# Attention with the values stationary in eight 64x32 tiles and the results turned back

**Profile.** One profiled execution on the slowest core, in us unless ns is written; L12 is line 12 of the kernel. 1 busy time (PEld: TensorE's weight loads), 2 busy tenths in 40 slices (PEclk: granted clock), 3 DMA queues, 4 the chain that ended last, 5 costly groups with the idle time before them and its releaser, 6 DMA issues. The chain is left out here.

```text
span 2333.3 us, 40339 instructions
## 1 busy us (share of the span) xinstructions
PE 2171.5 (93%) x15221; PEld 1855.4 (80%) x15221; DVE 1453.1 (62%) x3169; ACT 872.9 (37%) x1245; POOL 361.6 (15%) x347
## 2 busy tenths in 40 slices
PE   6999998638999769999998999999999999999998
PEld 4888887427898747777777888888888888888887
DVE  6888887785555368777776854545545555544444
ACT  2555554124555235555454322222222222222222
POOL 3111110106776411111112100000000000000000
PEclk9999999858999979999999999999999999999999
DMA  3121211104544312112213100000000000000000
GB/s 98 55 72 63 81 63 46 30 3 132 108 102 77 37 37 73 63 54 72 81 64 127 37 15 14 28 28 28 28 28 28 1 28 28 28 28 28 28 10 10
DMA packets 109098, 114.00 MB, mean 49 GB/s; under 512 B 16064, under 2 KB 97728, under 8 KB 108992
## 3 DMA queue, kind: packets, MB, share of 16 engines
q1 hardware_dynamic: 96704, 95.44, 12.8%
q0 software_dynamic: 12288, 17.05, 4.5%
HBM read 61.87 MB, written 50.59 MB: 48 GB/s over the span
## 5 line engine op out<-in xcount | busy, mean ns | idle before, releaser
L2224 DVE TENSOR_TENSOR zmix_hid<-zmix_act_gate,psum 128x1024 f32<-128x1024 f32 x128 | 156.3, 1221 | 378.6 <-issue 350.8
L2180 ACT ACTIVATE zmix_hid_hi<-zmix_hid 128x1024 fp32r<-128x1024 f32 x128 | 135.6, 1059 | 393.6 <-PE psum L144 232.5
L2172 ACT ACTIVATE zmix_act_gate<-psum 128x1024 f32<-128x1024 f32 x128 | 131.4, 1027 | 377.4 <-PE psum L144 377.3
L752 PE MATMUL psum<-att_v_cur,att_probs 128*128 128x96 f32 x2048 | 247.9, 277 | 3.1 <-ACT att_probs L911 3.1
L752 PEld LDWEIGHTS psum<-att_v_cur,att_probs 128*128 128x128 f32 x2048 | 238.1, 192 | 10.9 <-ACT att_probs L911 4.0
L2229 DVE TENSOR_TENSOR zmix_hid_lo<-zmix_hid,zmix_hid_hi 128x1024 fp32r<-128x1024 f32 x128 | 157.8, 1233 | 134.9 <-ACT zmix_hid_hi L2180 133.9
L142 PE MATMUL psum<-zmix_wd_hi,zmix_hid_hi 128*128 128x256 f32 x768 | 217.3, 283 | 2.2 <-DVE zmix_acc L2215 1.9
L143 PE MATMUL psum<-zmix_wd_lo,zmix_hid_hi 128*128 128x256 f32 x768 | 217.2, 283 | 0.0
L144 PE MATMUL psum<-zmix_wd_hi,zmix_hid_lo 128*128 128x256 f32 x768 | 217.1, 283 | 0.0
L2215 DVE SCALAR_TENSOR_TENSOR zmix_acc<-psum,opened_weight,zmix_acc 128x256 f32<-128x256 f32 x512 | 211.7, 476 | 1.6 <-PE psum L144 1.6
L911 ACT ACTIVATE att_probs<-psum 128x512 f32<-128x512 f32 x256 | 132.2, 604 | 144.4 <-PE psum L731 73.7
(11 more groups left out here) (395 smaller groups left out, 5445.2 us busy)
## 6 DMA issues: line engine op xcount, KB each, us to landing
x<-att_x_new SPq DMA_DIRECT2D x32, 512.0 KB, 2.9
att_x_in<-in_x SPq DMA_DIRECT2D x16, 512.0 KB, 3.8
rows<-att_normed_new SPq DMA_DIRECT2D x16, 512.0 KB, 3.0
att_x_in<-x SPq DMA_DIRECT2D x16, 512.0 KB, 3.8
turned<-att_newT SPq DMA_DIRECT2D x16, 512.0 KB, 2.8
zmix_acc<-x SPq DMA_DIRECT2D x16, 512.0 KB, 4.1
out_x<-zmix_acc SPq DMA_DIRECT2D x16, 512.0 KB, 3.2
moe_wd<-in_w_down SPq DMA_DIRECT2D x8, 768.0 KB
```

The lines of the kernel that those rows point to most:

```text
L752: m = pe.matmul(psum[:, 6 + t % 2, cols], probs[:, j, t * P:(t + 1) * P], v_cur[:, p, cols], start=True, stop=True)
L2172: act.activation(act_gate[:, :, :], psum[:, 0:2, :], ACT.Silu).then_inc(gate_out, 1)
L2180: act.activation(hid_hi[:, e % 2, :, :], hid[:, :, :], ACT.Copy).then_inc(hi_made, 1)
L2224: dve.tensor_tensor(hid[:, :, :], act_gate[:, :, :], psum[:, 2:4, :], ALU.mult).then_inc(up_out, 1)
```

**Starting point.**

- time, median of 3: 2336.3 us (2335.57 to 2337.42)
- the profiled execution: 2335.41 us, span 2333.3 us
- TensorE busy: 2171.5 us (93%)
- VectorE busy: 1453.1 us (62%)
- ScalarE busy: 872.9 us (37%)
- GpSimd busy: 361.6 us (15%)
- mean granted clock of TensorE: 0.968 of full speed

**Reference program.**

```python
def xattn(q, k, v, ...):                      # k = v = ctx of the batch
    Q, K, V = heads(q @ Wq + bq), heads(k @ Wk + bk), heads(v @ Wv + bv)
    s = einsum('bhqd,bhkd->bhqk', Q, K) / sqrt(16)
    s = where(mask, s, -1e8)                  # masks in the second layer only
    o = einsum('bhqk,bhkd->bhqd', softmax(s, -1), V)
    return merge(o) @ Wo + bo

x = x + xattn(layernorm(x), ctx, ctx, ...)
x = x + experts_0(layernorm(x), ...)          # router logits: layernorm(x) @ Wr
x = x + xattn(layernorm(x), ctx, ctx, ..., mask, pad)
x = x + experts_1(layernorm(x), ...)
```

**Change tried.** The values are now the stationary operand (64 keys x 32 columns: 16 of the head, one of ones, the rest zeros) and the exponentials the moving one, 512 columns at once. Four pairs of heads go into four column tiles and the two heads of a pair into two row tiles, so each half of the heads (`r`) is eight 64x32 tiles that write banks 6 and 7. ScalarE copies both banks to SBUF, TensorE turns them back in sixteen transposes per batch, and VectorE divides once per half of the heads instead of once per tile of rows. The rows of Wo are put into the resulting order on the host. The turning of new rows, the router and the logits of b - 1 move to b - 2, with a rest behind the loop. The maxima are reduced two tiles at a time, and their copy moves from VectorE to ScalarE.

```diff
-            def weighted_values(b, p, t):
-                if t == 0:
-                    pe.wait_ge(exp_done, done(NP, b, NP - 1))
+            def weighted_values(b, p, r):
+                pe.wait_ge(exp_done, done(NP, b, (r + 1) * PAIR_ROWS))
+                if r == 0:
                     pe.wait_ge(v_ready, b + 1)
                     after(pe, x_ready, done(KC, b, 0))
...
-                for j in range(NP):
-                    if t == 0 and j == NP - 1:
-                        pe.wait_ge(exp_done, done(NP, b, NP))
-                    cols = slice(j * 2 * VW, j * 2 * VW + PE_COLS)
-                    m = pe.matmul(psum[:, 6 + t % 2, cols], probs[:, j, t * P:(t + 1) * P], v_cur[:, p, cols],
-                                  start=True, stop=True)
+                else:
+                    pe.wait_ge(av_copied, done(2 * KC, b, 2))
+                pe.sem_inc(av_begun, 1)
+                for a in range(2):
+                    keys = slice(a * SK, (a + 1) * SK)
+                    for q in range(PAIR_ROWS):
+                        j = r * PAIR_ROWS + q
+                        m = pe.matmul(psum[q * SLOT:(q + 1) * SLOT, 6 + a, :], v_cur[keys, p, j, :], probs[keys, j, :], start=True, stop=True)
                 m.then_inc(av_made, 1)
 
+            def turn_values(b, r):
+                if r == 0:
+                    pe.wait_ge(av_copied, done(2 * KC, b, 2 * KC))
+                elif there(b + 1):
+                    pe.wait_ge(q_lo, done(KC, b + 1, KC))
+                else:
+                    pe.wait_ge(a_lo, done(KC, b, 0))
+                for a in range(2):
+                    for t in range(TT):
+                        m = pe.transpose(psum[:, 6 * (1 - r) + t // 2, (t % 2 * 2 + a) * P:(t % 2 * 2 + a + 1) * P], av_raw[:, r, a, t * P:(t + 1) * P], ident[:, :])
+                m.then_inc(av_turned, 1)
...
                 scores(b, p, 1)
+                weighted_values(b, p, 0)
                 if nxt:
                     queries(b + 1, 1 - p)
-                for t in range(TT):
-                    weighted_values(b, p, t)
-                    if t == 2 and there(b - 1):
...
-                        turn_new(b - 1, 1 - p)
-                    if nxt and t % 2 == 0:
-                        maxima(b + 1, 1 - p, t // 2)
-                if there(b - 1):
-                    route(b - 1, 1 - p)
+                    maxima(b + 1, 1 - p, 0)
+                weighted_values(b, p, 1)
+                turn_values(b, 0)
+                turn_values(b, 1)
+                if nxt:
+                    maxima(b + 1, 1 - p, 1)
+                if there(b - 2):
+                    pe.wait_ge(av_taken, done(KC, b, 1))
+                    turn_new(b - 2, p, 6)
                 turn_attention(b)
-                if there(b - 1):
-                    turn_logits(b - 1)
+                if there(b - 2):
+                    route(b - 2, p, 6)
                 if nxt:
                     turn_maxima(b + 1)
+                if there(b - 2):
+                    turn_logits(b - 2, 6)
...
             def close(n):
+                turn_new(n - 2, 0, 4)
                 outputs(n - 1)
+                route(n - 2, 0, 4)
                 if opening:
                     opening["gate_up"](pe)
+                turn_logits(n - 2, 4)
...
+            def values_copy(b, r):
+                act.wait_ge(av_made, done(KC, b, r + 1))
+                after(act, a_turned, b)
+                after(act, lg_turned, b - 2)
+                for a in range(2):
+                    act.activation(av_raw[:, r, a, :], psum[:, 6 + a, :], ACT.Copy).then_inc(av_copied, 1)
+
+            def maxima_copy(b):
+                act.wait_ge(max_turned, b + 1)
+                after(act, st_made, done(NP, b, 0))
+                act.activation(maxT[:, :], psum[:, 7, :], ACT.Copy).then_inc(max_ready, 1)
...
-                exps(b, range(0, 4))
+                exps(b, range(0, 2))
                 if there(b + 1):
                     input_hi(b + 1, 1 - p)
+                exps(b, range(2, 4))
...
                 exps(b, range(4, 8))
                 if there(b + 1):
-                    queries_hi(b + 1, 1 - p)
+                    queries_hi(b + 1, 1 - p, 0)
+                values_copy(b, 0)
+                if there(b + 1):
+                    queries_hi(b + 1, 1 - p, 1)
+                values_copy(b, 1)
...
+                if there(b + 2):
+                    input_norm(b + 2, p)
                 if there(b - 1):
                     new_norm(b - 1, 1 - p, half + p - 1)
...
-                if there(b - 1):
-                    new_copy(b - 1, 1 - p)
-                    logits_rows(b - 1)
+                if there(b - 2):
+                    new_copy(b - 2, p, half - 1, 6)
                 attention_hi(b)
+                if there(b - 2):
+                    logits_rows(b - 2, 6)
+                if there(b + 1):
+                    maxima_copy(b + 1)
...
-            def normalise(b, t):
-                if t == 0:
+            def normalise(b, r):
+                if r == 0:
                     after(dve, a_turned, b)
-                dve.wait_ge(av_made, done(TT, b, t + 1))
-                av = psum[:, 6 + t % 2, 0:H * VW].rearrange("p (h c) -> p h c", c=VW)
-                dve.reciprocal(recip[:, t, :], av[:, :, DH]).then_inc(av_recip, 1)
...
+                dve.wait_ge(av_turned, done(KC, b, r + 1))
+                av = psum[:, 6 * (1 - r):6 * (1 - r) + 2, :].rearrange("p k (n c) -> p (k n) c", c=SLOT)
+                dve.reciprocal(recip[:, r, :], av[:, :, DH]).then_inc(av_recip, 1)
...
```

More of the change, by code:

```diff
@@ L89, in sem, with layernorm_stats @@
         return self.const["sems"].take(f"{self.phase}_{name}")
-def layernorm_stats(dve, xs, parts, stats, mv, rstd, tmp, sem, start, passed, before=(), between=None):
+def layernorm_stats(dve, xs, parts, stats, mv, rstd, tmp, sem, start, passed, before=()):
     n = 0
@@ L124, in layernorm_stats @@
     for k in range(NEWTON):
-        if k == 1 and between:
-            between()
         dve.wait_ge(sem, start + n)
@@ L266, in clear @@
         pool.wait_ge(v_cleared, 1)
[L267 to L270, removed]
+        pool.memset(kv["v"][:, :, :, DH:DH + 1], 1.0).then_inc(v_cleared, 1)
+        pool.wait_ge(v_cleared, 2)
     def turn_context(pe):
@@ L360, in values_out @@
         if b == 0:
-            dve.wait_ge(v_cleared, 3)
+            dve.wait_ge(v_cleared, 2)
         dve.wait_ge(v_made, b + 1)
@@ L366, in values_out @@
             bias = bv[rows, :].rearrange("p (j a c) -> p j a c", a=2, c=DH)[:, :, a, :]
-            dve.tensor_tensor(kv["v"][rows, b, :, a * VW:a * VW + DH], heads, bias, ALU.add).then_inc(v_out, 1)
+            dve.tensor_tensor(kv["v"][rows, b, :, 0:DH], heads, bias, ALU.add).then_inc(v_out, 1)
     return dict(load=load, clear=clear, turn_context=turn_context, keys=keys, values=values, context_out=context_out,
@@ L487, in attention @@
         kb_hi, kb_lo = sc.sb("kb_hi", [P, 2, KC, 2, SK], F32R), sc.sb("kb_lo", [P, 2, KC, 2, SK], F32R)
-        v_cur = sc.sb("v_cur", [P, 2, (NP - 1) * 2 * VW + PE_COLS])
+        v_cur = sc.sb("v_cur", [P, 2, NP, SLOT])
         s_max = sc.sb("s_max", [P, TT, PAIR_ROWS, ROWS])
         maxT = sc.sb("maxT", [P, S], F32R)
-        by_row = sc.sb("by_row", [P, P])
         probs = sc.sb("probs", [P, NP, S])
-        recip = sc.sb("recip", [P, TT, H])
-        att = sc.sb("att", [P, TT, D])
+        av_raw = sc.sb("av_raw", [P, KC, 2, S])
+        by_row = av_raw[:, 1, 1, 0:P]
+        recip = sc.sb("recip", [P, KC, NT // 2])
+        att = av_raw[:, :, 0, :].rearrange("p c (t d) -> p c t d", d=P)
         aT_hi, aT_lo = sc.sb("aT_hi", [P, KC, S], F32R), sc.sb("aT_lo", [P, KC, S], F32R)
@@ L503, in attention @@
         x_loaded = [sc.sem(f"x_loaded{p}") for p in range(2)]
-        stored = [sc.sem(f"stored{p}") for p in range(2)]
+        stored, kept = [sc.sem(f"stored{p}") for p in range(2)], [sc.sem(f"kept{p}") for p in range(2)]
         ln = sc.sem("ln")
@@ L516, in attention @@
         st_made, exp_done = sc.sem("st_made"), sc.sem("exp_done")
-        av_made, av_recip, av_taken = sc.sem("av_made"), sc.sem("av_recip"), sc.sem("av_taken")
+        av_made, av_copied, av_turned = sc.sem("av_made"), sc.sem("av_copied"), sc.sem("av_turned")
+        av_recip, av_taken = sc.sem("av_recip"), sc.sem("av_taken")
+        av_begun = sc.sem("av_begun")
         a_turned, a_hi, a_lo = sc.sem("a_turned"), sc.sem("a_hi"), sc.sem("a_lo")
@@ L530, in batches @@
         def batches(eng, body, close=None):
[L532 to L536, removed]
+            for b in range(2):
+                body(b, b, 0)
+            with eng.Fori(1, B // 2 - 2) as r:
+                for p in range(2):
+                    body(r * 2 + p, p, r)
+            for b in range(B - 4, B):
                 body(b, b % 2, b // 2)
@@ L578, in store_normed @@
```

(151 more changed lines are left out.)

46 lines of the change are left out of this document (10 added, 36 removed).

**Predicted.** TensorE was taken to set the pace in the attention stages; 3.9 us less per batch, minus 0.8 for the chain, over some 29 batches gives 90 us, less about 6 for the router: 2336.3 - 84 = 2252 us, range 2210 to 2292.

**After the run.** Change in run time: -3.3%.

The changed kernel takes 2261.36 us (median of 4 runs, 2258.6 to 2264.34) against 2335.94 us of the kernel before in the same session: ratio 0.9674, 95% interval 0.9662 to 0.9686, 74.6 us less. The forecast was 2252 us, range 2210 to 2292 us.

A forecast was written before the change was run, and what follows sets the result against it.

The forecast's parts named there:

- overlap seen for four column tiles: Router's sixteen 128-column instructions took 0.64 us, eight full-width turns 1.09; eight tiles together should make the values product 1.9 us.
- 3.9 us less on TensorE: Per attention batch: old values product 7.7 us removed, sixteen turns 1.9 and new product 1.9 us added.
- the new chain: Serial exponentials, raw copies, turns, division, turned rows, next maxima over ScalarE and VectorE; takes back about 0.8 of 3.9 us.
- 3.1 us per batch over 29 batches: Attention loops: gain left after the chain's 0.8 us, over some 29 full batches, 90 us in all.
- the router's rest behind the loop: Router work that now falls into each layer's end, claimed to cost about 6 us of the gain.
- The strongest way to the other side: 64x32 tiles overlap only two at a time: product 7.5 us, 1.7 us more per batch, 2390 us; slower 0.10.
- 0.47 us for one alone: New values product: one float32 matmul of 512 columns, from 256 columns coming every 0.24 us.

**Why the prediction was right, and where its terms were off.**

**The main cause.** The time fell because the product with the values became short on TensorE, the engine that sets the pace of both attention loops. Per batch, 64 instructions with 128x96 results, which took about 7.7 us (32 of them 3.81 us), became 32 instructions of 512 columns in eight 64x32 tiles, which take two times 1.09 us. Sixteen turns, 1.97 us together, came on top, so TensorE's busy time fell from 21.32 to 17.69 us per batch in the first layer and from 24.11 to 20.58 us in the second. That this rests on all eight tiles was tried: with the same instructions in four 128x32 tiles, each result then summing over both heads of a pair, each group took 1.92 us instead of 1.09 us, and the kernel 2301.7 us instead of 2261.4 us. So 40.3 us of the gain hang on eight tiles instead of four. The other 33.5 us stay with four tiles and were not split further; there too the product and the turns, two times 1.92 us and 1.97 us, are shorter than 7.7 us. The Trainium skill lists 64x32 as a configuration of eight tiles that work independently ("TensorEngine Tiling (Array Packing)", Tiling Modes); the two group times here, 1.92 and 1.09 us, agree.

**The forecast that overlap seen for four column tiles would hold for eight tiles.** Right. The forecast put the product at 1.9 us; it takes 2.18 us, likely since each of the two groups has its own start and end, which was not shown apart. These 0.28 us, far more than the turns (forecast 1.9, measured 1.97 us), are where the forecast of 3.9 us less on TensorE became 3.6 us. Behind the first group the next full-width weight load sat idle for 0.84 us with no engine named as releaser, and started at 253.11 us, when the group's matmuls ended (252.09 us and 1.09 us more). The Trainium skill says that a change of tiling mode drains TensorE (same page, Key Properties); the trace agrees with it.

**The forecast that the new chain gives back 0.8 us per batch.** This term was mis-sized in the second layer. TensorE's idle time grew by 0.79 us in the first layer (1.01 to 1.80 us), as forecast, but by 1.13 us in the second (0.48 to 1.61 us), where TensorE had been tighter and so had less waiting to lose: afterwards it idles nearly as long in both. The place was named only in general. Most of it is one wait: the turns need the raw copies, ScalarE can start the second pair only when the second product ends, and TensorE has nothing else in its program there, so it idles for about 1.25 us of every batch. With two more copies put ahead of the second pair the wait became 2.23 us and the kernel 42.9 us slower, a part of it through TensorE's clock (last section). ScalarE was busy for only 15.1 of 19.5 us in a batch, and that share told nothing of this chain. The Trainium skill warns that with tiling the copying out of PSUM can become the bottleneck (same page, PSUM Bottleneck); the wait of 1.25 us for the copies points the same way, though TensorE, busy for 17.69 of 19.49 us, still sets the pace.

**The forecast of 3.1 us per batch over 29 batches.** The fifteen steps from batch to batch in the first layer gave 42.9 us, 2.86 each, those of the second 36.3 us, 2.42 each: 79.2 us over thirty steps where the forecast had 90 over 29 batches. The mean step is 2.64 us instead of 3.1 us. By the batches shown, about two thirds of that miss lie in TensorE's work, mainly the product, and one third in the idle time of the second layer.

**The forecast that the router's rest behind the loop costs 6 us.** The size came out, the reason did not, so the agreement is luck. The parts outside the loops took 5.7 us back, but the first layer's end became 3.0 us shorter, its start 2.9 us longer, the middle 2.0 us longer, and only the second layer's end, 52.5 to 56.3 us, is longer as forecast. With the router of the changed kernel put back to the batch just before, this end was 54.3 us, so about half of its growth can be the router's rest. With the later router alone put into the kernel before, neither end became longer (37.4 us for 39.2 us, and 52.1 us for 52.5 us). What the 5.7 us are stays open: each figure is one profiled execution, and the times of the changed kernel alone spread over 5.7 us from run to run.

**The strongest way to the other side, tiles that overlap two at a time, 2390 us.** It did not come: sixteen instructions of 512 columns in 1.09 us leave no room for it. By the forecast's estimate of 0.47 us for one alone, two at a time would have taken about 3.8 us.

**The rest of the change.** Turning the new rows and routing one batch later is not where the gain comes from: put alone into the kernel before, that kernel took 2330.4 us against 2335.2 us with batches of the same 22.33 us; taken out of the changed kernel, it took 2255.6 us with batches of the same 19.49 us. The division in two halves, the maxima reduced two tiles at a time, and their copy on ScalarE were not tried apart. VectorE's busy time fell from 18.65 to 17.20 us per batch, but VectorE did not set the pace before: TensorE stood idle for only 1.01 us per batch, the most that shorter waits could have given, and it idles longer now.

**What to carry to other kernels.**

When an operand is small in rows or columns, ask which side should be stationary: here long moving columns in small tiles needed half as many instructions for the product, each with a smaller weight load, and eight tiles were worth 0.83 us of 1.92 us over four in every group. Then follow the result out of PSUM: the copy behind a short product is a serial step between two engines, and unless the engine's program has other work to put there, a part of the gain waits in it, whatever the copying engine's mean share says. Moves of other steps that come bundled with such a change should be taken out alone once; here one of them, with its tail behind the loop, brought nothing that counts.

**What was not expected of the hardware.**

A longer wait cost more than its length, as the granted clock of TensorE fell with it. With two more copies of 512 columns on ScalarE ahead of the second pair of raw copies, the wait ahead of the turns was 2.23 us instead of 1.25 us. In the second layer the turns that followed took 1.97 us in one batch and 3.44 us in the next:

```profile
909.66 1.97 PE L766 MATMUL psum<-main_ident,att_av_raw 128*128 128x128 f32 x16 [2.23 <-ACT att_av_raw L929]
...
932.89 3.44 PE L766 MATMUL psum<-main_ident,att_av_raw 128*128 128x128 f32 x16 [2.23 <-ACT att_av_raw L929]
```

The stretches around both, the batch with the long turns first; the granted clock is the third number from the end:

```profile
932.60:936.00 3.40, 3.11 (x15) 3.11 (x16) 1.23 (x3) 3.40 (x8) 0.00 (x0) 0.51 0.00 0
909.30:911.60 2.30, 1.94 (x17) 1.89 (x18) 0.96 (x3) 2.30 (x6) 0.02 (x1) 1.00 0.00 0
```

In the batch with the long turns the granted clock was half (0.51, the 1.2 GHz level), in the other it was full (1.00, 2.4 GHz), after a wait of the same length. Ahead of the wait TensorE had been busy without a gap at full clock in both batches (1.00 from 902.00 to 907.40 us and from 924.10 to 930.67 us). Over two batches 1.47 us are lost to the clock (3.44 - 1.97), 0.74 us per batch; with the 0.98 us by which the wait itself grew that is 1.72 us, against 1.69 us by which the batch grew (23.88 - 22.19).

In the changed kernel, with its waits of 1.25 us, the granted clock was 1.00 in the stretches of both layers shown above and from 826.77 to 1137.20 us of the second layer, where its turns took 1.97 us. In the last batch of each layer, which has no next batch to work on, they took 3.55 and 3.50 us after a wait of 1.23 us. So that the longer wait makes the clock fall is argued from these two kernels and not shown; why it fell in one batch and not in the next, after the same wait, these runs do not show.
